# A two-layer attention and expert kernel: context work moved out of the opening, part of the router moved forward, and unread passes on TensorE

## The diff under test

The context's statistics, normalisation and transposes go from the context stage into steps -2, -1 and 0 of the attention, as do 12 of the 16 normalisations of x and the load of the stacked keys of batch 0. Twelve of the 16 router tiles are transposed and scored in the attention's last step, where the first key products stood; these go into the router stage, behind the first two of its four tiles. Two one-element activations load ScalarE's tables (Exp, Gelu) ahead of their first use. In the first experts the second bias is loaded to one row and added on TensorE by a product with a row of ones, in place of a load broadcast to 128 rows and an addition on VectorE. The rows' measuring and normalising in the attention stands ahead of the step's other work. Passes on TensorE whose result nobody reads are put behind the value products of the context stage (8 of 512 columns) and into steps -2 and -1 (14 of 256 columns in each).

```diff
-ROUTER_BANKS, BANK_RANK = (4, 5, 7), 6
+ROUTER_BANKS, BANK_RANK = (0, 1, 2), 3
+EARLY_TILES = 12
+FIRST_TILES = 4
 # context_stage, scalar
+                act.wait_ge(consts_set, 2)
+                nc.scalar.activation(table[:, :], k.half_neg[:, 0:1], ACT.Exp)
 # context_stage, gpsimd
                 inverse_roots(k, pool, x_sums, x_roots)
-                pool.wait_ge(ctx_sums, 1)
-                nc.gpsimd.tensor_tensor(crs[:, :, :], crs[:, :, :],
-                                        k.half_neg[:, 0:4].rearrange("p (b j) -> p b j", b=2),
-                                        ALU.pow).then_inc(ctx_roots, 1)
-                pool.wait_ge(k0_stored, 16 * 4)
                 pool.wait_ge(cleared, 4)
-                load_stacked_keys(k, pool, 0, k.stacked_in[0])
 # context_stage, tensor
-                pe.wait_ge(plain_in, 16)
-                pe.wait_ge(c_ready, 1)
-                for b in range(BATCH):
...
-                last.then_inc(cT_made, 1)
+                for _ in range(8):
+                    nc.tensor.matmul(k.PS[:, 6, :], wv0[:, 0, 0:P], wv0[:, :, :].rearrange("p c d -> p (c d)"),
+                                     start=True, stop=True)
 # context_stage, vector
-                dve.wait_ge(x_roots, 1)
-                for t in range(TILES):
-                    apply_normalisation(k, t)
                 dve.wait_ge(spread_in, 16)
...
-                dve.wait_ge(c_in, 16)
-                for b in range(BATCH):
...
+                dve.wait_ge(x_roots, 1)
+                for t in range(FIRST_TILES):
+                    apply_normalisation(k, t)
 # attention0_stage, gpsimd
+                load_stacked_keys(k, pool, 0, k.stacked_in[0])
+                root_context()
                 k.clear_spent()
 # attention0_stage, tensor
+                def keep_busy(passes):
+                    for _ in range(passes):
+                        nc.tensor.matmul(k.PS[:, BANK_B, 0:D], k.wq0[:, 0, 0:P], k.wq0[:, 0, :], start=True, stop=True)
...
+                def route_rows(first, end):
+                    for t in range(first, end):
+                        turn_row(t)
+                        if t > 1:
+                            score_row(t - 2)
+                early = {1: (0, 4), 2: (4, 7), 3: (7, 9), 7: (9, EARLY_TILES)}
                 for s in range(-2, BLOCKS0 + 1):
                     if real(s + 2):
                         turn_x(s + 2)
+                    if s < 0:
+                        keep_busy(2)
+                    if s == 0:
+                        turn_context()
...
                         make_q(s + 2)
+                    if s < 0:
+                        keep_busy(2)
                     for u in range(NU):
                         if real(s + 2):
                             for _ in range(TOPS_BEFORE[u]):
                                 score(s + 2, n)
+                        if s < 0:
+                            keep_busy(1)
...
-                        if s == BLOCKS0 and u in (1, 2, 7, 8):
-                            first_keys((1, 2, 7, 8).index(u))
+                        if s == BLOCKS0 and u in early:
+                            route_rows(*early[u])
 # attention0_stage, vector
+                    if real(s - 2):
+                        measure_rows(s - 2)
+                        normalise_rows(s - 2)
+                    if s == -2:
+                        for tile in range(FIRST_TILES, TILES):
+                            last = apply_normalisation(k, tile)
+                        last.then_inc(normed, 1)
+                        measure_context()
+                    if s == -1:
+                        normalise_context()
+                    if s == 0:
+                        scale_context()
                     if real(s + 2):
                         low_q(s + 2)
 # experts0_stage
-                    sp.dma_start(b2_sb[:, r, :], b2[bass.ds(e, 1), :].to_broadcast((P, D))).then_inc(b2_in[r], 16)
+                    sp.dma_start(b2_sb[:, r, :], b2[bass.ds(e, 1), :]).then_inc(b2_in[r], 16)
...
+                    pe.wait_ge(b2_in[r], 16 * (j + 1))
+                    nc.tensor.matmul(k.PS[:, BANK_Y + r, 0:D], k.small["ones"][0:1, :], b2_sb[:, r, :],
+                                     start=False, stop=True).then_inc(downed, 1)
...
-                    nc.vector.tensor_tensor(y[:, r, :], k.PS[:, BANK_Y + r, 0:D], b2_sb[:, r, :],
-                                            ALU.add).then_inc(y_ready, 1)
+                    nc.vector.tensor_copy(y[:, r, :], k.PS[:, BANK_Y + r, 0:D]).then_inc(y_ready, 1)
 # route0_stage: the router's tiles 12 to 15 only, keys(0) behind the first two
-                router_tensor(k, pe, E0, k.small["wr0"], xn_ready, turned, hT, hT_ready, scored)
+                pe.wait_ge(k.kv_w_in, 16 * 3)
+                router_tensor(k, pe, E0, k.small["wr0"], xn_ready, turned, hT, hT_ready, scored, keys)
                 keys(1)
...
+                nc.scalar.activation(table[:, :], k.half_neg[:, 0:1], ACT.Gelu)
```

More of the change, by code:

```diff
@@ L435, in attention0_stage @@
         counted, measured, rooted = sem("counted"), sem("measured"), sem("rooted")
-        k.first_keys_made = sem("first_keys_made")
+        C = k.w1_sb[:, 0, :].rearrange("p (b j d) -> p b j d", b=BATCH, j=2)
+        cst, cmv, crs = sb("cst", [P, BATCH, 2, 6]), sb("cmv", [P, BATCH, 2, 2]), sb("crs", [P, BATCH, 2])
+        normed, ctx_sums, ctx_roots, c_ready, cT_made, context_ready = (sem(n) for n in (
+            "normed", "ctx_sums", "ctx_roots", "c_ready", "cT_made", "context_ready"))
+        rows_ready, rows_turned, rowsT_ready, rows_scored = (sem(n) for n in (
+            "rows_ready", "rows_turned", "rowsT_ready", "rows_scored"))
+        rowsT = k.values_main[:, :, :, :].rearrange("p b h v -> p (b h v)").rearrange("p (r c q) -> p r c q", c=KC, q=P)
         assert SLOT_STORES == -(-ROWS0 // (ZM * P)) + -(-MLP_ROWS // (ZM * P))
@@ L555, in turn_x @@
                     at_least(pe, q_ready, B)
+                    if 2 * B == FIRST_TILES:
+                        pe.wait_ge(normed, 1)
                     for i in range(2):
@@ L560, in turn_x, with turn_context @@
                     last.then_inc(x_turned, 1)
+                def keep_busy(passes):
+                    for _ in range(passes):
+                        nc.tensor.matmul(k.PS[:, BANK_B, 0:D], k.wq0[:, 0, 0:P], k.wq0[:, 0, :], start=True, stop=True)
+                def turn_context():
+                    pe.wait_ge(c_ready, 1)
+                    for b in range(BATCH):
+                        for j, (a, rows) in enumerate(CTX_SPLIT):
+                            for c in range(KC):
+                                last = nc.tensor.transpose(
+                                    k.PS[:, BANK_O + b, c * CTX + a:c * CTX + a + rows],
+                                    C[0:rows, b, j, c * P:(c + 1) * P], k.ident[0:rows, 0:rows])
+                    last.then_inc(cT_made, 1)
                 def make_q(B):
@@ L611, in weigh @@
                     pe.wait_ge(raised, NU * B + NU // 2 * (half + 1))
+                    if B == 0 and half == 0:
+                        pe.wait_ge(context_ready, 1)
                     at_least(pe, kept, 2 * B + half - 1)
@@ L649, in project_o, with turn_row, score_row @@
                     last.then_inc(o_made, 1)
[L651 to L654, removed]
+                def turn_row(t):
+                    if t == 0:
                         pe.wait_ge(tops_ready, BLOCKS0)
[L656 to L659, removed]
+                        pe.wait_ge(raised, NU * BLOCKS0)
+                    pe.wait_ge(rows_ready, t // 2 + 1)
+                    at_least(pe, rowsT_ready, t - 2)
+                    for c in range(KC):
+                        last = nc.tensor.transpose(k.PS[:, ROUTER_BANKS[t % 3], c * P:(c + 1) * P],
+                                                   k.XN[:, t, c * P:(c + 1) * P], k.ident)
+                    last.then_inc(rows_turned, 1)
+                def score_row(t):
+                    pe.wait_ge(rowsT_ready, t + 1)
+                    for c in range(KC):
+                        last = nc.tensor.matmul(k.PS[:, BANK_RANK, t * E0:(t + 1) * E0], rowsT[:, t % 4, c, :],
+                                                k.small["wr0"][:, c, :], start=c == 0, stop=c == KC - 1)
+                    last.then_inc(rows_scored, 1)
+                def route_rows(first, end):
[4 more added lines that the diff above has]
+                early = {1: (0, 4), 2: (4, 7), 3: (7, 9), 7: (9, EARLY_TILES)}
                 for s in range(-2, BLOCKS0 + 1):
@@ L728, in keep_o, with keep_row @@
                                          ACT.Copy).then_inc(oT_ready, 1)
+                def keep_row(t):
+                    act.wait_ge(rows_turned, t + 1)
+                    if t == 0:
+                        act.wait_ge(weighed, 2 * BLOCKS0)
+                    at_least(act, rows_scored, t - 3)
+                    nc.scalar.activation(rowsT[:, t % 4, :, :],
```

(78 more changed lines are left out.)

55 lines of the change are left out of this document (24 added, 31 removed).

## The computation

```python
x = x + L0_xattn(layernorm(x), ctx, ctx, Wq, bq, Wk, bk, Wv, bv, Wo, bo)  # 16 heads of 16, softmax
x = x + L0_ffn(layernorm(x), wr, br, w1, b1, w2, b2)   # 8 experts 256->1024->256, argmax router
x = x + L1_xattn(layernorm(x), ctx, ctx, ...)          # 16 heads of 64, no softmax; keys from layernorm(ctx)
x = x + L1_ffn(layernorm(x), ...)                      # 16 experts, top 2, capacity 256

# L0_ffn
scores = x @ wr + br
expert_id = argmax(scores)
h = gelu(x @ w1[e] + b1[e]);  y = h @ w2[e] + b2[e]    # for the row's expert e
```

## Where the time went without the edit

| | |
|---|---|
| median of 3 runs | 983.78 us (982.4 to 984.39) |
| the profiled execution | 984.7 us, span 982.9 us |
| mean granted TensorE clock | 0.883 |
| TensorE matmul busy | 791.9 us (81%) |
| VectorE busy | 585.0 us (60%) |
| ScalarE busy | 464.1 us (47%) |
| GpSimd busy | 346.3 us (35%) |
| context stage | 0 to about 49 us |
| first attention | about 49.8 to 248 us |
| router and second keys and values | about 248 to 322 us |
| first experts | about 322 to 505 us |

### Its profile

The page is one execution under the profiler, slowest core; times in us unless marked ns, Lnnn a source line. Parts: engine busy times, 40 slices in busy tenths (PEclk is TensorE's granted clock), DMA queues, the critical chain, the costliest instruction groups (busy, mean ns, idle before and its releaser), DMA issues. The chain is left out here.

```text
span 982.9 us, 16267 instructions
## 1 busy us (share of the span) xinstructions
PE 791.9 (81%) x5720; PEld 698.5 (71%) x5720; DVE 585.0 (60%) x1417; ACT 464.1 (47%) x898; POOL 346.3 (35%) x353
## 2 busy tenths in 40 slices
PE   3078878789989798999842799999999734999995
PEld 2045556556837698989841689989899733999995
DVE  5535454553241455556542678888998577777773
ACT  0012433444321666767640355555465424788781
POOL 5537222330153012212244345446464430133333
PEclk8555999999597899999975799999999956999998
DMA  7169566540031798899938000000010116577863
GB/s 241 20 133 147 114 105 127 119 101 1 1 123 49 275 346 316 309 324 357 313 104 171 0 1 1 1 17 29 12 47 6 42 39 203 189 236 231 236 174 38
DMA packets 63040, 130.27 MB, mean 133 GB/s; under 512 B 13652, under 2 KB 49505, under 8 KB 53248
## 3 DMA queue, kind: packets, MB, share of 16 engines
q1 hardware_dynamic: 42480, 107.92, 32.6%
q0 software_dynamic: 20208, 20.21, 12.6%
q10 hardware_dynamic: 288, 1.31, 0.3%
HBM read 105.45 MB, written 25.80 MB: 134 GB/s over the span
## 5 line engine op out<-in xcount | busy, mean ns | idle before, releaser
L158 PE MATMUL PS<-w_high,e_hT_high 128*128 128x256 f32 x376 | 109.6, 292 | 4.0 <-DVE e_hT_low L1052 4.0
L158 PE MATMUL PS<-w_low,e_hT_high 128*128 128x256 f32 x376 | 106.7, 284 | 0.0
L158 PE MATMUL PS<-w_high,e_hT_low 128*128 128x256 f32 x376 | 106.7, 284 | 0.0
L2332 POOL DMA_INDIRECT out<-keyval,e_to x24 | 49.8, 2075 | 119.2 <-DVE keyval L2385 105.1
L1832 POOL TENSOR_TENSOR rn<-ss,half_neg 128x16 f32<-128x16 f32 x16 | 46.6, 2916 | 92.0 <-DVE ss L1944 92.0
L158 PEld LDWEIGHTS PS<-w_high,e_hT_high 128*128 128x128 f32 x376 | 72.3, 192 | 4.3 <-issue 4.1
L158 PEld LDWEIGHTS PS<-w_low,e_hT_high 128*128 128x128 f32 x376 | 72.4, 193 | 0.0
L579 PE MATMUL PS<-keys,q_high 128*128 128x308 f32 x128 | 53.8, 465 | 22.9 <-DVE peak L761 19.3
L158 PEld LDWEIGHTS PS<-w_high,e_hT_low 128*128 128x128 f32 x376 | 72.2, 192 | 0.0
L1038 POOL TENSOR_TENSOR e_seen<-half_neg 128x1 f32 (+1 forms) x23 | 13.9, 605 | 158.6 <-DVE e_y L1082 158.6
L2342 DVE TENSOR_TENSOR w_low<-w_sb,w_high 128x2048 fp32r<-128x2048 f32 x22 | 50.3, 2288 | 26.0 <-ACT w_high L2290 26.0
(11 more groups left out here) (308 smaller groups left out, 2368.7 us busy)
## 6 DMA issues: line engine op xcount, KB each, us to landing
w_sb<-in_e0w SPq DMA_DIRECT2D x24, 1024.0 KB, 7.0
w_sb<-in_e1w SPq DMA_DIRECT2D x23, 1024.0 KB, 5.3
e_w_other<-in_e0w SPq DMA_DIRECT2D x22, 1024.0 KB, 7.2
stack<-q_dram POOLq DMA_DIRECT2D x48, 128.0 KB, 4.9
slots<-zeros SPq DMA_DIRECT2D x6, 520.0 KB, 6.0
e_rows<-slots SPq DMA_DIRECT2D x12, 260.0 KB, 6.7
e_rows<-slots SPq DMA_DIRECT2D x23, 128.5 KB, 2.7
e_b_sb<-in_e0b SPq DMA_DIRECT2D x23, 128.0 KB, 3.7
```

The costliest lines, as they stand in the source:

```text
L158: ins = nc.tensor.matmul(out, left(a), right(b), start=first and n == 0, stop=last and n == 2)
L2332: nc.gpsimd.indirect_dma_start(out=k.out, out_offset=bass.IndirectOffsetOnAxis(ap=to[:, i, n:n + 1], axis=0), in_=y[:, i % Y_RING, n, :], ...
```

## Timing with the edit

The kernel now needs 3.2% less time.

| | before | after |
|---|---|---|
| median of 4 runs | 984.09 us (982.4 to 988.63) | 952.48 us (951.08 to 955.24) |
| ratio | | 0.9677, 95% interval 0.9652 to 0.9701 |
| span of the profiled execution | 982.9 us | 949.3 us |
| mean granted TensorE clock | 0.883 | 0.920 |

The kernel became faster by 31.6 us, where 18.8 had been forecast; 952.48 lies 1.5 us under the range.

The account below looks back on a forecast made before the run. The prediction took the start for a chain over engines with TensorE mostly waiting. From 983.8 us it took 18.8 (start) and 3 (router), added 3 (bias) and 0 for the passes: 965 us, between 954 and 977.

Parts of the forecast that it names:

- The earlier start: Opening: with context work, 12 normalisations and key loads moved, first transposes of X start near 31 us, 18.8 us earlier.
- 2.7 us of handover: Opening: gap kept between VectorE's part, ending near 28.2 us, and the first transposes, near 31 us.
- One side remark of the forecast: Opening: the key loads, moved into the next stage, end before the first queries are scored; no size given.
- The passes whose result nobody reads: Attention's first steps: 28 unread passes cost 13 us at the high clock, needed products halve; 0, between -4 and +10.
- The moved work of VectorE: Next stage, the attention: the work moved there fits idle time of VectorE; no cost was given.
- The router: Router stage: 12 moved tiles save 12.8 us, first keys take back up to 7.6, attention's tail grows some 2: -3.
- The experts' bias: First experts: 23 bias products on TensorE, 10.9 us at 0.47, against a 128 KB load less each: +3.

## Review

### Why the prediction was right on the direction and wrong on the size

The forecast was 965 us, in a range from 954 to 977, and faster with a chance of 0.93. The kernel took 952.48 us, 31.6 less than before. Five of its steps are judged here.

**The earlier start: right, and the main cause.** The prediction took the context's work, 12 normalisations and the key loads off the path ahead of the first transposes and let these start near 31 us, 18.8 earlier. They started at 28.7 us instead of 49.8, 21.1 us earlier, and that is the largest part of the 33.6 us by which the profiled span fell. The forecast kept 2.7 us of handover between the stages; the transposes stood 0.3 us behind VectorE's last normalisation (28.35 to 28.66), so the 2.3 us of error are in that term. Without the unread passes the start stood at 28.9 us, so it doesn't depend on them. The move was not run by itself: that its 21.1 us reach the end undiminished is read from the traces, stretch by stretch. The runs bear it out by what they leave over: taking back the passes, the normalisation's place, the bias and the router's tiles, one at a time, moved the median from 952.48 us by +11.3, -8.6, +6.2 and +2.4, in sum 11.3 of the 31.6, which leaves 20.3. Nor were the move's parts separated. Before, GpSimd's key loads ended last, at 47.12 us, and VectorE's context work at 42.5 (40.30 + 2.22), so moving the context's work alone would not have brought the start to 28.7. One side remark of the forecast missed: the key loads were to end before the first queries are scored, but those were scored from 34.71 us and the loads were issued until 40.16. It cost little, as the pipeline filled in 39.2 us without the passes and in 38.5 before.

**The passes whose result nobody reads: taken for nothing, and worth 7.7 us.** The prediction put this term at 0: it let the gain of shorter needed products be eaten by 13 us of passes. From the first transposes to the first exponents' products it took 38.5 us before, 31.5 with the whole change, 39.2 with the change less the passes, and 30.8 with the passes alone in the kernel before. So they are worth 7.7 us there in either kernel. The medians moved by more, 11.1 us with the passes alone (974.75 against 985.81) and 11.3 with the passes taken out of the changed kernel (963.76 against 952.48); where the rest comes from is not shown. The row that explains the 7.7 is the granted clock: 0.50 from 60 to 90 us before, 1.00 from 40 to 100 us after; four query products took 3.78 us at the low level (1.2 GHz) and 1.98 at the high one (2.4 GHz). With them gone the clock between 40 and 50 us was 0.50 again. What they cost was mis-sized because most passes stood where TensorE would have waited for VectorE's maxima: in step -1 the 16 scores with their ten passes took some 8 us (48.0 to 56.1), and VectorE's maxima 7.91 us of that without a gap. The page "TensorE: Matmul & The Clock Gate" of the Trainium skill, section "What's actually happening", says that "the default state is throttled, and activity releases the throttle"; the 0.50 without the passes between 40 and 50 us and the 1.00 with them agree. The eight passes ahead of the attention add nothing: without them it took 31.6 us from transposes to exponents instead of 31.5, and the kernel took 949.71 us in all.

**The moved work of VectorE: taken as free, and it cost 8 us.** The prediction said that the moved work fits idle time of VectorE. It gave no term to one move, the rows' normalisation put at the head of each step. There VectorE stood for roots that GpSimd computes only behind its loads and, in every other step, a bias addition of 2.35 us. It stood 37.7 us in seven waits, and in step 6 TensorE stood 5.28 us behind it; the mean granted clock from 190 to 200 us was 0.68. The stretch between the first and last exponents' products became 4.3 us longer than before. With the normalisation put back behind the fourth unit the waits were 0.8 us, the stretch 142.7 us instead of 150.7, and the kernel took 943.9 us, 8.6 less than the changed one. The page "PSUM — Partial Sum Buffer" of the Trainium skill, section "Engine vs sequencer instructions", calls the queues of ScalarE, VectorE and GpSimd strict FIFO; the timeline agrees: VectorE's next work, the division for which TensorE waited, starts at 191.39 us, right behind the late normalisation (190.74 us, 0.73 long).

**The router: forecast -3, measured -6.8, in part by chance.** The step reckoned 12.8 us saved for 12 tiles of the router, less up to 7.6 for the first keys and 2 for the longer tail. The stretch from the last exponents' products to the experts' first rows fell from 89.4 us to 82.6. Up to the router's last tile it took 31.0 us before and 22.6 with the change, and 27.0 with all 16 tiles put back into their stage. So the 12 tiles gave 4.4 us; where the other 4.0 came from is open. The first keys took 3.60 us in the kernel with the tiles put back, where the forecast had up to 7.6. Behind the last tile it took 58.4 us before and 60.0 after, but between 55.5 and 61.9 in the changed kernel and four others in which this part is the same, with a mean clock of 0.88 where it was short and 0.78 to 0.79 where it was long. A part of that size is chance, and the kernel with all tiles put back, at 954.85 us, is not to be told from the changed one.

**The experts' bias: forecast +3, measured -4.** The step charged TensorE with 23 bias products, 10.9 us in all, and let idle time take most of them. It left out what stood on the other side: the bias load and what it waits for. SyncE's program issues the weights and the bias one behind the other. Before, its load of the bias, broadcast to 128 rows, waited until VectorE had copied out an earlier tile's result, and the next weights were issued behind it; the change makes it wait for TensorE only, a line that the diff doesn't show. With this load and VectorE's addition put back, SyncE stood 80.4 us there in 21 waits, the weights were issued 3.0 to 5.6 us after their buffer was free, and ScalarE waited 46.5 us for them. In the changed kernel they were issued within 0.17 us, and ScalarE waited 2.7. The stage took 204.2 us with the load put back, as before (204.3), and 200.3 in the changed kernel; three kernels with the broadcast load took 202.9 to 204.3, five with the one-row load 200.3 to 200.6. Issued weights landed after 7.4 us at the median with the broadcast load and 7.1 without; what its 128 KB cost by themselves was not run. TensorE's busy time in the stage went from 36.25 of 40 us (400 to 440 us) to 40.00 of 40, so it had taken in the products without the stage getting longer.

In sum the forecast's terms were off by -2.3 (start), -7.0 (passes), +4.3 (normalisation), -3.8 (router) and -7.0 (bias), and the rest of the kernel by +1.0: together -14.8 on -18.8, which is the 33.6 us of the profiled spans. The time left the range because the passes and the bias, put at 0 and +3, gave 7 and 4 us. That it left it by only 1.5 us is luck: the cost of the normalisation, which no term named, hid 8 us of gain.

### What to carry to other kernels

Where a window shows TensorE busy and its granted clock at 0.50, price needed products at both levels before calling added passes a cost; passes put where the engine waits anyway cost little, and here 28 of them returned 7.7 us. In a stage where an engine waits for weights, look at the waits of the queue that issues them: a small load in front of them that waits for a slow engine delays them more than its bytes show, here by 3 to 5.6 us a tile. When an operation that needs another engine's result is moved to the head of a step, look where that engine's program stands at that moment: this one move gave back 8.6 us of the gain. Before reading a few microseconds out of one stretch of one profile, look at the same stretch in kernels that leave it alone: one here varied by 6.4 us.

### What the runs showed of the hardware that was not expected

- TensorE's clock fell behind a pause and took differently long to come back over the same products. Behind a pause of 4.40 us it was 0.50 from 259 to 281 us in the changed kernel, with TensorE nominally busy all 22 us. In the kernel without the first eight passes, behind the same pause of 4.40 us, it was 0.51 over 14 us (257 to 271) and 1.00 from there to 279. 8 us more at half the clock are about 4 us of work, of the 4.3 by which their profiles differ between the last exponents' products and the experts' first rows.
- A load of 128 KB per tile beside 2 MB of weights left the weights' time from issue to landing nearly as it was (7.4 us at the median against 7.1), while ScalarE's waits for weights differed by 44 us and the stage by 3.9: the weights were issued later, not carried more slowly.
- The 23 bias products, of one row each, were expected at 0.47 us; each of their 46 instructions shows a median of 426 ns of overlapping busy time, and TensorE went from 90% to 100% busy without the stage getting longer.
